# Attention and expert feed-forward on one core: all PV matmuls of a batch in one burst, one step later

## The chip, the cores and the metric

The kernel runs on one core of a Trainium2 chip. Its time is device time in microseconds (us), taken over several executions; the median of the kernel before is 320.15 us (three runs, 320.01 to 320.23). One further execution was profiled, and it has a time of its own, 316.99 us.

## The reference, cut to what matters

`x` and `ctx` are 16 batches of 128 rows by 128 columns. Attention has 16 heads of 8 columns and two softmaxes for each head:

```python
q1, q2 = qh @ wq1, qh @ wq2          # per head, from layernorm(x)
k1, k2 = kh @ wk1, kh @ wk2          # per head, from ctx
s1, s2 = q1 @ k1.T / sqrt(8), q2 @ k2.T / sqrt(8)
attn = softmax(s1) - gain * softmax(s2)
o = attn @ vp                        # the PV product
o = (o - mean(o)) / sqrt(var(o) + EPS)   # per head, 8 columns
x = x + o.reshape(B, S, D) @ wo.T
# then a mixture of 8 experts, the best 2 for each row:
x = x + sum over chosen e of share_e * (silu(xn @ w1s[e]) @ w2s[e])
```

## The kernel before, in words

**Stages.** After a start-up of about 33 us the attention runs as 16 steps, one for each batch, up to about 203 us; then 39 tiles of 128 rows go through their experts, and the results are gathered, weighted and stored. There is no scheduler: each engine has its own list of instructions, written out by hand in the function `step` of each engine's block, and each engine works through its list strictly in that order. Counting semaphores hold an instruction back until what it needs is there, and all that stands behind it on the same engine waits with it. Tensors live in fixed buffers: scores of the maxima pass go to two PSUM banks (`p_max`), scores of the softmax pass to two others (`p_mix`), the PV product to one (`p_v`).

**One step of TensorE (lines 725 to 790).** Step i finishes batch i's softmax scores, finds the row maxima of batch i+1, and projects batch i+2:

- `turn_max(i)` at the end of step i-1 (L624) turns the row maxima that VectorE found. VectorE copies them (`keep_max`, L1083) and SyncE copies them by DMA into the query buffer `u_t` (`place_max`, L339); `score_mix(i, 0)` waits for that copy. I let a step begin at this `turn_max`.
- `maxima(0)`, `maxima(1)` (L619): scores of batch i+1 for the row maxima. They need the keys of batch i+1, which four DMAs (L349) copy from `k_t` to `k_p` in the step before.
- `turn_x(i+2)` (L583, L584): the next input and context are transposed; ScalarE copies them out (L894).
- `mix(i-1, 2)`, `mix(i-1, 3)` (L643): PV groups 2 and 3 of batch i-1. A group is four matmuls of 128x32 weights, each on its own 32 output partitions; a float32 matmul shows as two instructions, so a burst of two groups shows as x16.
- `project(i+2)` (L588, L589): q and v of batch i+2. VectorE then splits and copies them (`split_q` L1062 and L1064, `keep_v` L1070).
- Then eight `score_mix(i, h)` (L632), each followed by an exponential on ScalarE (L909) that writes the probabilities `prob`, and between them `maxima(2)` to `maxima(7)`, the key and query transposes (L595, L607), the normalisation of batches i-1 and i-2 (L652, L657, L661). Just ahead of `score_mix(i, 6)` stand `mix(i, 0)` and `mix(i, 1)`, PV groups 0 and 1 of this step's own batch.
- `score_max(b, k)` waits until the maximum of `k-2` has been found, since it writes that PSUM bank again.

**One step of VectorE (lines 1299 to 1335).** `find_max` (L1077) reduces each `p_max` bank: 0 and 1, then `split_q`, `keep_v`, the residual and its statistics for batch i-2, then 2, 3, 4, then `divide(i-1)` (L1091 to L1094), then 5, 6, 7 and `keep_max`. In steps 6 to 8 and 10 to 14 the routing to the experts (`route`, short instructions on small tiles) is threaded between the maxima; steps 6, 10 and 13 also transpose and gate rows on TensorE (`turn_rows`, `gate`).

**Buffers that the change touches.** `prob` is one buffer of 128 x 4 x 4 x 256 floats; `exp(b, h)` (L906) waits for `mixed >= b`, that is for the PV product of batch b-1. `y_sb` holds attention's result plus the input until the end; `xc_sb` holds the centred input, read for the last time when batch b is normalised on GpSimd (L500) some steps ahead. At the end of step 14 VectorE writes the list of expert tiles (`tiles_ready`), and SyncE then starts the loads for the experts (L392).

Of the kernel before, what the change touches and what calls it, by code (L numbers as in the profile page):

```python
# [31 lines left out]
B, S, D = 16, 128, 128  # L32
H, HD = 16, 8
NT = 2
Q = 4
G = H // Q
R = 32
LIVE = 3
HALF = Q // 2
# [61 lines left out]
def after(eng, semaphore, count):  # L101

    if not isinstance(count, int) or count > 0:
        eng.wait_ge(semaphore, count)


def build(nc, x, ctx, wq1, wk1, wq2, wk2, wv, wo, gain, gate_w, w1s, w2s,
          c_weights, c_routing, c_tiles,
          slots, results, out):
    with ExitStack() as stack:  # L110
        def sb(name, shape, dt=F32):
            return stack.enter_context(nc.sbuf_tensor(name, shape, dt))

        def pb(name, shape):
            return stack.enter_context(nc.psum_tensor(name, shape, F32))

        def sem(name):
            return stack.enter_context(nc.semaphore(name))
# [3 lines left out]
        ctx_sb = sb("ctx_sb", [128, B, D])  # L122
        xc_sb = sb("xc_sb", [128, B, D])
        sq_sb = sb("sq_sb", [128, B, D])
        y_sb = sb("y_sb", [128, B, D])
        col = sb("col", [128, 6, B])
        stats = sb("stats", [128, 6])
        root = sb("root", [128, 4])
# [35 lines left out]
        v_pad = [sb(f"v_pad{u}", [128, Q, Q * (R + HD)]) for u in range(LIVE)]  # L164
# [2 lines left out]
        u_t = [sb(f"u_t{u}", [128, G, NT, S], F32R) for u in range(LIVE)]  # L167
        nmax = sb("nmax", [128, Q, G, NT])
        nmax_t = sb("nmax_t", [Q * G * NT, S], F32R)
        prob = sb("prob", [128, G, Q, NT * S])  # L170
        o_sb = sb("o_sb", [128, NT * S])
        rden = sb("rden", [128, NT, H])
        o1 = sb("o1", [128, H, HD - 1])
# [48 lines left out]
        p_v = pb("p_v", [128, 512])  # L222
# [34 lines left out]
        mix_scored = sem("mix_scored")  # L257
        exp_done = sem("exp_done")
        mixed = sem("mixed")
# [55 lines left out]
        def _(sp):  # L315
# [47 lines left out]
            def read_entries(j):  # L363

                count = min(AHEAD, (N_FIRST if j < N_FIRST else N_TILE) - j)
                tiles, k = (tiles_first, j) if j < N_FIRST else (tiles_last, j - N_FIRST)
                sp.load(entry[:2 * count], tiles[0:1, 2 * k:2 * k + 2 * count])
                return count
# [21 lines left out]
                    sp.dma_start(slots[bass.ds(row, T), :], zeros[:, 0:ROW]).then_inc(padded, 16)  # L390

            sp.wait_ge(tiles_ready, 1)  # L392
            count = read_entries(0)
            for k in range(count):
                load_up(k, k)
# [172 lines left out]
        def _(pe):  # L568
# [67 lines left out]
            def mix(b, u, g):  # L636

                pe.wait_ge(exp_done, 8 * b + 2 * g + 2)
                if g == 0:
                    pe.wait_ge(v_kept, b + 1)  # L640
                    after(pe, mix_kept, b)
                for q in range(Q):
                    m = nc.tensor.matmul(p_v[R * q:R * q + R, 0:256], v_pad[u][:, q, R * g:R * g + R], prob[:, g, q, :],  # L643
                                         start=(g == 0), stop=(g == G - 1))
                if g == G - 1:
                    m.then_inc(mixed, 1)
# [78 lines left out]
            def step(i, u, tail=True, tail2=True, more=True, most=True):  # L725
# [3 lines left out]
                def maxima(k):  # L729
                    if more:  # L730
                        score_max(i + 1, v, k)
# [6 lines left out]
                if i in GATED_AT:  # L738
                    turn_rows(GATED_AT[i])
                if tail:  # L740
                    mix(i - 1, (u + 2) % LIVE, 2)
                    mix(i - 1, (u + 2) % LIVE, 3)
                if most:
                    project(i + 2)
                score_mix(i, u, 0)
# [29 lines left out]
                maxima(5)  # L775
                score_mix(i, u, 5)
                maxima(6)
                mix(i, u, 0)
                mix(i, u, 1)
                score_mix(i, u, 6)  # L780
                maxima(7)
                if most:
# [9 lines left out]
            for i in range(B):  # L792
                step(i, i % LIVE, tail=i >= 1, tail2=i >= 2, more=i < B - 1, most=i < B - 2)
# [73 lines left out]
        def _(act):  # L867
# [37 lines left out]

            def exp(b, h):  # L906
                act.wait_ge(mix_scored, 8 * b + h + 1)
                after(act, mixed, b)
                nc.scalar.activation(prob[:, h // 2, HALF * (h % 2):HALF * (h % 2) + HALF, :].rearrange("p k n -> p (k n)"),  # L909
                                     p_mix[h % 2][:, :], ACT.Exp).then_inc(exp_done, 1)  # L910

            def head_scale(b):
# [605 lines left out]
```

## Time and profile before

| | |
|---|---|
| median of three runs | 320.15 us |
| the profiled execution, its own time | 316.99 us |
| its span, first to last instruction | 315.0 us |
| mean granted TensorE clock, share of full speed | 0.955 |
| attention steps 0 to 14 | 33.06 to 191.64 us of the span |
| a step without routing or gating | 10.08 us |

The profile is that of one execution. The span is shorter than the execution's own time by 2 us that lie around it. The page's row of granted clock shows full speed in every slice from 39 to 205 us, so durations of the attention steps after step 0 are at one clock.

### The profile page before, as it was taken

The page shows a single profiled execution, that of the slowest core. Times are in us where ns is not written, and L with a number is a line of the kernel's source. Part 1 is how long each engine was busy: PE and PEld are TensorE (multiplying, and loading weights), DVE is VectorE, ACT ScalarE, POOL GpSimd, SP SyncE. Part 2 cuts the span into 40 slices and gives each one's busy share as a digit, 9 for nine tenths or more (in the row PEclk, how much of TensorE's full clock was granted, in tenths as well). Part 3 has the DMA queues.
Part 4 walks back from the last instruction along what each step waited for, and adds up shares of the span by engine and source line. Part 5 has one row for each costly group of instructions (what it writes and reads, how often), then busy time and mean ns, then how long its engine had stood idle before and what let it go on. Part 6 is the DMA issues. An engine that isn't in the chain of part 4 may idle for free.

```text
span 315.0 us, 6891 instructions
## 1 busy us (share of the span) xinstructions
PE 261.0 (83%) x2020; PEld 207.8 (66%) x2020; DVE 191.3 (61%) x580; ACT 169.7 (54%) x399; POOL 130.2 (41%) x246
## 2 busy tenths in 40 slices
PE   0586799999999899999999887679998899999600
PEld 0464666776677567767776654359997899999500
DVE  6258858787887898868987979516720211111236
ACT  2223458776786686777776855543333333333324
POOL 5321204324331432475543546602477764444400
PEclk9999799999999999999999999958999999999955
DMA  4991011101110111111201210523767886675076
GB/s 107 297 286 33 2 37 36 37 16 24 37 34 3 39 33 29 27 47 44 63 10 37 53 37 27 178 75 101 184 181 201 237 233 183 180 200 147 9 217 182
DMA packets 40789, 30.75 MB, mean 98 GB/s; under 512 B 5157, under 2 KB 34603, under 8 KB 40754
## 3 DMA queue, kind: packets, MB, share of 16 engines
q1 hardware_dynamic: 38482, 26.11, 32.6%
q0 software_dynamic: 2272, 4.22, 3.8%
q8 instruction: 17, 0.28, 0.4%
q14 instruction: 18, 0.15, 0.2%
HBM read 19.60 MB, written 6.71 MB: 84 GB/s over the span
## 4 chain that ended last, share of the span: by engine, by line
PE 56%; DVE 11%; DMA 10%; issue 5%; SPq 5%; ACT 3%; POOL 3%; POOLq 0%; DVEq 0%
PE p_mix L815 11%; PE p_max L619 7%; PE p_v L643 6%; DVE nmax L1077 6%; PE p_b L826 5%; PE p_mix L632 5%; PE p_v L826 5%; DMA k_p<-k_t 4%; PE p_x L588 3%; SPq L349 2%; PE p_b L661 2%; POOL slots L515 2%; PE p_k L595 2%; DMA ctx_sb<-results 2%; PE p_max L798 1%
## 5 line engine op out<-in xcount | busy, mean ns | idle before, releaser
L1077 DVE TENSOR_REDUCE nmax<-p_max 128x4 f32<-128x512 f32 x128 | 85.1, 681 | 7.4 <-PE p_max L619 6.3
L909 ACT ACTIVATE prob<-p_mix 128x512 f32<-128x512 f32 x128 | 73.4, 595 | 19.1 <-PE p_mix L632 17.6
L632 PE MATMUL p_mix<-u_t,k_p 128*128 128x256 f32 x256 | 56.4, 311 | 2.1 <-DMA u_t<-nmax_t 1.9
L619 PE MATMUL p_max<-k_p,u_t 128*128 128x512 f32 x128 | 54.1, 447 | 3.9 <-DMA k_p<-k_t 2.2
L999 ACT ACTIVATE hid_t<-p_mix 128x512 f32<-128x512 f32 x39 | 23.3, 597 | 51.5 <-PE p_mix L815 51.5
L558 POOL DMA_INDIRECT results<-ys,dest x39 | 38.3, 983 | 28.9 <-DVE dest L1420 21.6
L632 PEld LDWEIGHTS p_mix<-u_t,k_p 128*128 128x128 f32 x256 | 42.0, 192 | 12.5 <-ACT prob L909 7.6
L815 PE MATMUL p_mix<-xs_t,w 128*128 128x128 f32 x312 | 45.5, 291 | 0.7 <-issue 0.7
L815 PEld LDWEIGHTS p_mix<-xs_t,w 128*128 128x128 f32 x312 | 39.4, 198 | 3.1 <-issue 1.1
L515 POOL DMA_INDIRECT slots<-rows_x,slot x32 | 31.9, 998 | 9.6 <-issue 7.6
L643 PE MATMUL p_v<-prob,v_pad 128*32 128x256 f32 x512 | 34.5, 385 | 0.0
L619 PEld LDWEIGHTS p_max<-k_p,u_t 128*128 128x128 f32 x128 | 23.7, 195 | 8.5 <-DVE nmax L1077 3.2
L472 POOL TENSOR_TENSOR u_x<-u_x,zero 128x256 fp32r<-128x256 f32 x16 | 9.8, 613 | 40.2 <-DVE u_x L1062 40.2
L478 POOL TENSOR_TENSOR od<-o 128x112 f32<-128x112 f32 x14 | 5.9, 423 | 46.7 <-DVE o L1094 46.7
L826 PE MATMUL p_v<-w_all,hid_t 128*128 x160 | 21.4, 277 | 0.0
L643 PEld LDWEIGHTS p_v<-prob,v_pad 128*32 128x32 f32 x512 | 13.2, 109 | 12.1 <-issue 6.0
L826 PE MATMUL p_b<-w_all,hid_t 128*128 x152 | 20.3, 276 | 0.0
L826 PEld LDWEIGHTS p_v<-w_all,hid_t 128*128 128x128 f32 x160 | 19.7, 194 | 0.2
L1427 DVE COPY ys<-p_b 128x128 f32<-128x128 f32 x19 | 5.5, 291 | 23.2 <-PE p_b L826 23.2
L1062 DVE CAST u_x<-p_x 128x256 fp32r<-128x256 f32 x16 | 6.8, 423 | 20.0 <-PE p_x L589 20.0
L826 PEld LDWEIGHTS p_b<-w_all,hid_t 128*128 128x128 f32 x152 | 18.5, 192 | 0.2
L1427 DVE COPY ys<-p_v 128x128 f32<-128x128 f32 x20 | 5.8, 290 | 20.9 <-PE p_v L826 20.9
(192 smaller groups left out, 430.5 us busy)
## 6 DMA issues: line engine op xcount, KB each, us to landing
w<-in_L_ffn_w1s_dram SPq DMA_DIRECT2D x39, 256.0 KB, 3.3
k_p<-k_t SPq DMA_DIRECT2D x64, 64.0 KB, 2.1
xs<-slots SPq DMA_DIRECT2D x39, 64.5 KB
w_all<-in_L_ffn_w2s_dram SPq DMA_DIRECT2D x8, 256.0 KB, 5.3
x_sb<-results SPq DMA_DIRECT2D x4, 256.0 KB, 4.6
ctx_sb<-results SPq DMA_DIRECT2D x4, 256.0 KB, 5.1
out_dram<-y_sb SPq DMA_DIRECT2D x4, 256.0 KB, 2.4
x_sb<-in_x_dram SPq DMA_DIRECT2D x1, 768.0 KB
```

The lines of the kernel that those rows point to most:

```text
L472: nc.gpsimd.tensor_tensor(rows[:, :, HD:2 * HD], rows[:, :, 0:HD].bitcast(F32), zero[:, :].unsqueeze(2).broadcast_to([128, NT * H, HD]), A ...
L515: nc.gpsimd.indirect_dma_start(slots, bass.IndirectOffsetOnAxis(slot[:, c, b:b + 1], 0), rows_x[:, c, b, :], None).then_inc(done, 16)
L558: nc.gpsimd.indirect_dma_start(results, bass.IndirectOffsetOnAxis(dest[u][:, :], 0), ys[u][:, :], None, bounds_check=last_result, oob_is_e ...
L619: nc.tensor.matmul(p_max[k % 2][:, :], u_t[u][:, g, t, :], k_p[u][:, g, :, :].rearrange("p q s -> p (q s)"), start=True, stop=True).then_i ...
L632: m = nc.tensor.matmul(p_mix[h % 2][:, 256 * k:256 * k + 256], k_p[u][:, h // 2, HALF * (h % 2) + k, :], u_t[u][:, h // 2, :, :].rearrange ...
L643: m = nc.tensor.matmul(p_v[R * q:R * q + R, 0:256], v_pad[u][:, q, R * g:R * g + R], prob[:, g, q, :], start=(g == 0), stop=(g == G - 1))
L815: m = nc.tensor.matmul(p_mix[u][:, T * c:T * c + T], w1[w][:, 128 * c:128 * c + 128], xs_t[u][:, :], start=True, stop=True)
L826: m = nc.tensor.matmul(p_y[:, 0:D], hid_t[u][:, c, :], w2_all[:, bass.ds(e, 1), c, :].rearrange("p e d -> p (e d)"), start=(c == 0), stop= ...
L909: nc.scalar.activation(prob[:, h // 2, HALF * (h % 2):HALF * (h % 2) + HALF, :].rearrange("p k n -> p (k n)"), p_mix[h % 2][:, :], ACT.Exp ...
L999: nc.scalar.activation(hid_t[u][:, :, :].rearrange("p c s -> p (c s)"), p_mix[u][:, :], ACT.Silu).then_inc(silu_done, 1)
L1077: nc.vector.tensor_reduce(nmax[:, :, k % G, k // G], p_max[k % 2][:, :].rearrange("p (n s) -> p n s", s=S), AX.X, ALU.max, negate=True).th ...
L1427: nc.vector.tensor_copy(ys[u][:, :], (p_v, p_b)[j % 2][:, 0:D]).then_inc(ys_kept, 1)
```

## The change

All four PV groups of a batch stand in one burst in the next step, where groups 2 and 3 stood; only the last batch keeps its old order. `prob` has two buffers, used by turns, and `exp(b, h)` waits for the PV product of batch b-2 instead of b-1. `y_sb` becomes another name for `xc_sb`. SyncE gets one more wait ahead of the first expert loads.

```diff
-        y_sb = sb("y_sb", [128, B, D])
+        y_sb = xc_sb
-        prob = sb("prob", [128, G, Q, NT * S])
+        prob = [sb(f"prob{u}", [128, G, Q, NT * S]) for u in range(2)]
...
             sp.wait_ge(tiles_ready, 1)
+            sp.wait_ge(mix_scored, 8 * (B - 2))
             count = read_entries(0)
...
                 for q in range(Q):
-                    m = nc.tensor.matmul(p_v[R * q:R * q + R, 0:256], v_pad[u][:, q, R * g:R * g + R], prob[:, g, q, :],
+                    m = nc.tensor.matmul(p_v[R * q:R * q + R, 0:256], v_pad[u][:, q, R * g:R * g + R], prob[b % 2][:, g, q, :],
                                          start=(g == 0), stop=(g == G - 1))
...
                 if tail:
-                    mix(i - 1, (u + 2) % LIVE, 2)
-                    mix(i - 1, (u + 2) % LIVE, 3)
+                    for g in range(G):
+                        mix(i - 1, (u + 2) % LIVE, g)
                 if most:
                     project(i + 2)
                 score_mix(i, u, 0)
...
                 score_mix(i, u, 5)
                 maxima(6)
-                mix(i, u, 0)
-                mix(i, u, 1)
+                if i == B - 1:
+                    mix(i, u, 0)
+                    mix(i, u, 1)
                 score_mix(i, u, 6)
                 maxima(7)
...
             def exp(b, h):
                 act.wait_ge(mix_scored, 8 * b + h + 1)
-                after(act, mixed, b)
-                nc.scalar.activation(prob[:, h // 2, HALF * (h % 2):HALF * (h % 2) + HALF, :].rearrange("p k n -> p (k n)"),
+                after(act, mixed, b - 1)
+                nc.scalar.activation(prob[b % 2][:, h // 2, HALF * (h % 2):HALF * (h % 2) + HALF, :].rearrange("p k n -> p (k n)"),
                                      p_mix[h % 2][:, :], ACT.Exp).then_inc(exp_done, 1)
```

On TensorE, in the first half of a step without gating, from `turn_max` to `project`, the program before has:

```order
L624 MATMUL p_x<-weights_c,nmax 32x128
L619 MATMUL p_max<-k_p,u_t 128x512 x2
L583 MATMUL p_x<-weights_c,xn 128x128
L584 MATMUL p_x<-weights_c,ctx_b 128x128
L643 MATMUL p_v<-prob,v_pad 32x256 x8
L588 MATMUL p_x<-qk_w,xt 128x256
L589 MATMUL p_x<-v_w,xt 128x128
```

and now, one line further down in the file:

```order
L625 MATMUL p_x<-weights_c,nmax 32x128
L620 MATMUL p_max<-k_p,u_t 128x512 x2
L584 MATMUL p_x<-weights_c,xn 128x128
L585 MATMUL p_x<-weights_c,ctx_b 128x128
L644 MATMUL p_v<-prob,v_pad 32x256 x16
L589 MATMUL p_x<-qk_w,xt 128x256
L590 MATMUL p_x<-v_w,xt 128x128
```

The PV burst ahead of `project` has grown from 8 matmuls to 16 (an `x8` of this listing shows as x16 in the profile). In the second half of the same step, from `maxima(5)` to the next `turn_max`, the program before has:

```order
L619 MATMUL p_max<-k_p,u_t 128x512
L632 MATMUL p_mix<-u_t,k_p 128x256 x2
L619 MATMUL p_max<-k_p,u_t 128x512
L643 MATMUL p_v<-prob,v_pad 32x256 x8
L632 MATMUL p_mix<-u_t,k_p 128x256 x2
L619 MATMUL p_max<-k_p,u_t 128x512
L607 MATMUL p_k<-weights_c,u_x 128x128 x4
L632 MATMUL p_mix<-u_t,k_p 128x256 x2
L624 MATMUL p_x<-weights_c,nmax 32x128
```

and now:

```order
L620 MATMUL p_max<-k_p,u_t 128x512
L633 MATMUL p_mix<-u_t,k_p 128x256 x2
L620 MATMUL p_max<-k_p,u_t 128x512
L633 MATMUL p_mix<-u_t,k_p 128x256 x2
L620 MATMUL p_max<-k_p,u_t 128x512
L608 MATMUL p_k<-weights_c,u_x 128x128 x4
L633 MATMUL p_mix<-u_t,k_p 128x256 x2
L625 MATMUL p_x<-weights_c,nmax 32x128
```

The eight PV matmuls between `maxima(6)` and `score_mix(6)` are gone from there.

## Rows read from the trace of the kernel before

**Rows 1.** The page: instructions of each engine; the chain by engine; a DMA queue.

```profile
PE 261.0 (83%) x2020; PEld 207.8 (66%) x2020; DVE 191.3 (61%) x580; ACT 169.7 (54%) x399; POOL 130.2 (41%) x246
...
PE 56%; DVE 11%; DMA 10%; issue 5%; SPq 5%; ACT 3%; POOL 3%; POOLq 0%; DVEq 0%
...
q8 instruction: 17, 0.28, 0.4%
```

**Rows 2.** Timeline of TensorE, step 9: start, duration, line, shape, count, idle before.

```profile
126.77 0.27 PE L624 MATMUL p_x<-weights_c,nmax 128*32 128x128 f32 x1 [0.20 <-DVE nmax L1077]
126.90 0.71 PE L619 MATMUL p_max<-k_p,u_t 128*128 128x512 f32 x2
...
127.78 1.07 PE L643 MATMUL p_v<-prob,v_pad 128*32 128x256 f32 x16
128.78 0.70 PE L588 MATMUL p_x<-qk_w,xt 128*128 128x256 f32 x2
...
133.35 0.48 PE L619 MATMUL p_max<-k_p,u_t 128*128 128x512 f32 x1
...
133.91 0.39 PE L619 MATMUL p_max<-k_p,u_t 128*128 128x512 f32 x1
134.23 1.07 PE L643 MATMUL p_v<-prob,v_pad 128*32 128x256 f32 x16
135.23 0.50 PE L632 MATMUL p_mix<-u_t,k_p 128*128 128x256 f32 x2
135.57 0.40 PE L619 MATMUL p_max<-k_p,u_t 128*128 128x512 f32 x1
...
136.85 0.27 PE L624 MATMUL p_x<-weights_c,nmax 128*32 128x128 f32 x1 [0.20 <-DVE nmax L1077]
```

**Rows 3.** Timeline of VectorE in the same step.

```profile
129.74 0.42 DVE L1062 CAST u_x<-p_x 128x256 fp32r<-128x256 f32 x1 [0.75 <-PE p_x L589]
...
134.38 1.28 DVE L1077 TENSOR_REDUCE nmax<-p_max 128x4 f32<-128x512 f32 x2
136.01 0.69 DVE L1077 TENSOR_REDUCE nmax<-p_max 128x4 f32<-128x512 f32 x1 [0.35 <-PE p_max L619]
```

**Rows 4.** Timeline of TensorE, step 15: a PV burst of one group.

```profile
199.62 0.64 PE L643 MATMUL p_v<-prob,v_pad 128*32 128x256 f32 x8
```

**Rows 5.** Timeline of VectorE, step 7, around its last two maxima.

```profile
114.72 0.69 DVE L1077 TENSOR_REDUCE nmax<-p_max 128x4 f32<-128x512 f32 x1
115.32 0.27 DVE L1208 TENSOR_TENSOR run<-run 128x40 f32<-128x40 f32 x1
115.51 0.68 DVE L1077 TENSOR_REDUCE nmax<-p_max 128x4 f32<-128x512 f32 x1
```

**Rows 6.** DMA from 70.6 to 74.1 us: queue, packets, MB, share; issues, median landing.

```profile
q8 instruction: 1, 0.02, 2.0%
...
k_p<-k_t SPq DMA_DIRECT2D x2, 64.0 KB, 2.7
```

**Rows 7.** DMA from 81.0 to 83.2 us.

```profile
k_p<-k_t SPq DMA_DIRECT2D x2, 64.0 KB, 2.0
```

**Rows 8.** Timeline of TensorE: the first `maxima(0)` after steps 0, 3, 6, 9, 12.

```profile
44.08 0.47 PE L619 MATMUL p_max<-k_p,u_t 128*128 128x512 f32 x1 [0.36 <-DMA k_p<-k_t]
74.08 0.47 PE L619 MATMUL p_max<-k_p,u_t 128*128 128x512 f32 x1 [0.24 <-DMA k_p<-k_t]
106.36 0.47 PE L619 MATMUL p_max<-k_p,u_t 128*128 128x512 f32 x1 [0.59 <-DMA k_p<-k_t]
137.21 0.47 PE L619 MATMUL p_max<-k_p,u_t 128*128 128x512 f32 x1
169.62 0.47 PE L619 MATMUL p_max<-k_p,u_t 128*128 128x512 f32 x1 [0.51 <-DMA k_p<-k_t]
```

**Rows 9.** Timeline of TensorE: the first `score_mix` of steps 14 and 15.

```profile
184.02 0.51 PE L632 MATMUL p_mix<-u_t,k_p 128*128 128x256 f32 x2 [0.62 <-DMA u_t<-nmax_t]
...
194.17 0.51 PE L632 MATMUL p_mix<-u_t,k_p 128*128 128x256 f32 x2 [1.27 <-DMA u_t<-nmax_t]
```

## The prediction

> **What bounds the kernel now.** I read the page's chain first: TensorE carries 56% of it [rows 1], and inside the attention nearly all of that is steps of one shape. So I read one step as a timeline, TensorE first. From `turn_max` at 126.77 to the next at 136.85 it takes 10.08 us, and TensorE's only shown waits in it are 0.20 us for the last maximum [rows 2]. That looks like "TensorE is the bound, so fewer drains on TensorE is a gain". VectorE's timeline of the same step says more. It waits 0.75 us, until 129.74, for the projection; that is the only wait shown on it until 136.01, where the last maximum waits 0.35 us for its scores [rows 3]. So a step has two halves with different limits:
>
> - From `turn_max` (126.77) to the projection (128.78) TensorE alone sets the time, and VectorE stands and waits for it.
> - From there to the next `turn_max` both engines run almost full, side by side. TensorE is late by 0.35 us at the end; take TensorE's work away and VectorE is the limit almost at once.
>
> The change takes TensorE work out of the second half and puts it into the first.
>
> **What is added in the first half.** Two more groups stand ahead of `project`. A burst of two groups (x16) lasts 1.07 us [rows 2], one of one group (x8) 0.64 [rows 4]: eight instructions add 0.43 us, so sixteen add 0.86. The upper bound is a whole burst from its start to that of `project`, 127.78 to 128.78, 1.00 us [rows 2]; since the added groups follow others of their kind I take 0.86. Nothing hides it: `project`, the wait of `split_q` for it, and all later maxima of the step stand behind it in order. Steps 1 to 13 have a `project`, so 13 x 0.86 = 11.2 us. In steps 14 and 15 there is none, and the first `score_mix` there already waits 0.62 and 1.27 us for the copy of the maxima [rows 9]. That hides the 0.86 in step 15 and most of it in step 14: 0 to 0.24 us, I take 0.
>
> **What is removed in the second half.** From `maxima(6)` at 133.91 to `maxima(7)` at 135.57 are 1.66 us with the burst; the same pair without one, 133.35 to 133.91, takes 0.56 [rows 2]. So TensorE loses 1.10 us of work here, 0.24 more than it gains above. What of it comes back is decided by the last maximum. Its scores may be written when maximum 5 is found: that one starts at 134.38 and lasts about 0.68, so it ends at 135.06. A released TensorE instruction follows about 0.15 later (maximum 7 ends at 136.70, `turn_max` starts at 136.85), and scores to maximum took 135.57 to 136.01, 0.44. So the last maximum can start at 135.06 + 0.15 + 0.44 = 135.65 instead of 136.01: 0.36 us come back [rows 2, 3]. VectorE itself, with maxima 0.60 apart, is free at about 135.6 as well.
>
> In steps with routing even that is not there. In step 7 the maxima start at 114.72 and 115.51, and 0.69 + 0.27 us less an overlap fill the time between them: VectorE has no gap [rows 5]. I take 0 for steps 6 to 8 and 10 to 13, with 0.36 as the other end. That leaves steps 1, 2, 4 and 5 here, 4 x 0.36 = 1.4 us, and steps 0, 3 and 9 below.
>
> **A second effect, on late keys.** The first `maxima` of the steps that follow steps 0, 3, 6, 9 and 12 wait for `k_p<-k_t` [rows 8]. In an undisturbed step that matmul starts 0.13 us after `turn_max` (126.77 to 126.90 [rows 2]), ahead of the end that `turn_max` is shown with, so the loss is the idle time shown plus 0.14: 0.50, 0.38, 0.73 and 0.65 us in four of them; in step 9 it is 137.21 - 136.85 - 0.13 = 0.23. The late copies land 2.7 us after issue in the median of their last two, and a packet of queue 8, "instruction", runs beside them [rows 6]; an undisturbed pair takes 2.0 and has none [rows 7]. Of the 14 key copies from batch 2 on, six are late like this, and all six have that packet within their last 3 to 4 us (the sixth is in step 13); of the eight others none has. The 17 such packets of the page go with TensorE: matmuls and weight loads are 4,040 of the 6,891 instructions, about 240 to a packet, while no other engine has 600 [rows 1]. And the six start during the PV burst of the second half or just behind it, where sixteen loads and sixteen matmuls are issued in 1 us. So I read them as tied to a place in TensorE's program. The change moves 32 instructions from before that place to behind it, which is into the next step's first half; TensorE then reaches the same count only about when it issues the next `turn_max`, and the keys have landed by then.
>
> The Trainium skill, "Runtime: NRT & Kernel Launch", section "Instruction fetch mechanics", says that an engine's program is refilled in blocks of 256 instructions by a DMA queue of its own; 17 packets of 0.28 MB agree with that [rows 1].
>
> If the keys come in time, each of these steps gets back its loss, and in steps 0, 3 and 9 also the 0.36 us of the last maximum, which late keys would otherwise hide: 0.86 + 0.74 + 0.73 + 0.59 + 0.65 = 3.6 us. The other end is 0, if the packets stay where they are. Step 13's late keys bring nothing: step 14 waits for the copy of the maxima, which counts from `turn_max`. I take 3.6, because all six lie at the moved burst.
>
> **Edits at no cost.** The second buffer of probabilities: `exp(b, 0)` stands behind `score_mix(b, 0)`, which on TensorE stands behind the whole PV product of batch b-1, in both orders. The wait it relaxes was never the last one, so it brings nothing; it costs nothing, since the same exponentials run. `y_sb` in the place of `xc_sb`: same shapes, same instructions. SyncE's new wait asks for the scores of batch 13, done in step 13; the list of tiles that it already waits for is written at the end of step 14, so the new wait is over when it is reached.
>
> **The sum.** 11.2 - 1.4 - 3.6 = +6.2 us. The profiled execution took 316.99 us (span 315.0 and 2.0 around it), so it would take 323.2; the median of the runs stands 3.16 above it, which gives 326.3.
>
> **The rivals.**
>
> - *Keys stay late.* The packets still fall into the key copies, by a run-ahead of TensorE's queue that I can't see, or into others. Then only 1.4 us return: +9.8, or +10.0 with step 14's remainder; 330.1. For it: the packets' distances are uneven. Against: six of six at the burst.
> - *TensorE alone bounds, and the change is faster.* If VectorE is not really tied to the projection, each step saves the 0.24 us of one change between 32-column and full-width work: 15 x 0.24 = 3.6 us, 316.5; with the keys in time as well, 3.6 more, 312.9. It decides from the point where VectorE has 0.5 us or more to spare between projection and last maximum beside the 0.35 it shows. For it: TensorE has 56% of the chain. Against: VectorE's 0.75 us wait for the projection, and no other until the end [rows 3].
> - *It evens out.* All of the 0.86 us comes back in each step; 320.2. VectorE would need 0.86 us of idle time in the second half, and it shows 0.35.
>
> The Trainium skill, "TensorEngine Tiling (Array Packing)", section "Key Properties", says that a change of tiling mode drains TensorE; the trace agrees, as the matmul pair behind the burst takes 0.50 us (135.23). By that rule alone one burst in place of two is a gain, which is the faster rival.
>
> **How the numbers follow.** Forecast (a longer first half, keys in time) 0.65; keys stay late 0.22; TensorE alone 0.07; it evens out 0.06. About 0.2%, 0.64 us, is what a measurement of this kernel can tell from no change. The first two cases lie wholly above that: with 0.01 of the last one, slower 0.88; within 0.2% the other 0.05 of it; faster 0.07. The range: at the low end the seven routed steps also return 0.36 each (2.5 us), which gives 323.8, and I go to 323.4 for step 0, whose copy was later than its loss; at the high end the keys stay late with step 14's remainder, 330.1, and I go to 330.6 because the burst may cost up to 1.00. That leaves out the third and fourth case, and a little at each side.
>
> **What would show it.** In the profile after: a PV burst of x32 of about 1.9 us ahead of L589; VectorE's wait for the projection grown from 0.75 to about 1.6 us; a quiet step of about 10.6 us instead of 10.08, a routed one 0.9 longer; the wait of `turn_max` for the last maximum grown from 0.20 to 0.6 us or more; `maxima(0)` not waiting for `k_p` after steps 0, 3, 6, 9 and 12. A step shorter than 10.08 us with VectorE's wait still 0.75 would refute the first term; late keys in the same steps, the third.

## The result, and the profile after

The changed kernel takes 330.1 us (median of four runs, 328.27 to 330.82), the kernel before beside it 320.12 (320.01 to 320.23): 1.0309 times as long, 95% interval 1.0257 to 1.036, or 10.0 us more. The forecast was 326.3 with a range of 323.4 to 330.6. The direction and the first term of the sum came as forecast; the time came out at the place of the first rival, "keys stay late" (330.1). That it came so close is in part luck: two errors of about 1.5 us cancel, as the part on the prediction shows. The profiled execution took 329.83 us.

The page of the changed kernel: the counts of instructions, the chain by engine, the queue of instruction packets, to set beside [rows 1].

```profile
PE 265.2 (81%) x2020; PEld 213.8 (65%) x2020; DVE 190.5 (58%) x580; ACT 168.2 (51%) x399; POOL 130.2 (40%) x246
...
PE 51%; DVE 15%; DMA 10%; issue 6%; SPq 5%; ACT 4%; POOL 3%; POOLq 0%; DVEq 0%
...
q8 instruction: 17, 0.28, 0.4%
```

Each engine runs as many instructions as before. In the chain TensorE has fallen from 56% to 51% and VectorE risen from 11% to 15%. Now the same quiet step, step 9, first TensorE's timeline, against [rows 2].

```profile
133.32 0.27 PE L625 MATMUL p_x<-weights_c,nmax 128*32 128x128 f32 x1 [0.29 <-DVE nmax L1079]
...
134.43 1.93 PE L644 MATMUL p_v<-prob,v_pad 128*32 128x256 f32 x32
136.30 0.70 PE L589 MATMUL p_x<-qk_w,xt 128*128 128x256 f32 x2
...
141.42 0.40 PE L620 MATMUL p_max<-k_p,u_t 128*128 128x512 f32 x1
141.66 0.40 PE L633 MATMUL p_mix<-u_t,k_p 128*128 128x256 f32 x2
142.64 0.50 PE L620 MATMUL p_max<-k_p,u_t 128*128 128x512 f32 x1 [0.58 <-DVE nmax L1079]
...
144.01 0.27 PE L625 MATMUL p_x<-weights_c,nmax 128*32 128x128 f32 x1 [0.20 <-DVE nmax L1079]
```

The step takes 144.01 - 133.32 = 10.69 us instead of 10.08. The burst lasts 1.93 us, and the projection starts 2.98 us after `turn_max` instead of 2.01. In the second half the burst is gone, and where it stood TensorE now waits 0.58 us for VectorE, ahead of the scores of maximum 7. VectorE's timeline of the step, against [rows 3]:

```profile
137.26 0.42 DVE L1064 CAST u_x<-p_x 128x256 fp32r<-128x256 f32 x1 [1.72 <-PE p_x L590]
...
139.13 0.69 DVE L1079 TENSOR_REDUCE nmax<-p_max 128x4 f32<-128x512 f32 x1
...
141.90 1.97 DVE L1079 TENSOR_REDUCE nmax<-p_max 128x4 f32<-128x512 f32 x3
```

The wait for the projection has grown from 0.75 to 1.72 us, and the last three maxima run as one piece: the 0.35 us wait of maximum 7 is gone. The list of waits (total us, times, longest) has the wait for the projection over the whole span, first for the kernel before, then for the changed one, 12.8 us more:

```profile
DVE u_x L1062 <- PE p_x L589: 20.0, 14, 6.9
```

```profile
DVE u_x L1064 <- PE p_x L590: 32.8, 16, 7.4
```

The chain of waits of the same step (start, us, what) shows who sets the time in which half:

```profile
134.50 1.86 PE p_v L644 x32
136.37 0.63 PE p_x L589 x2
...
138.86 0.25 PE p_max L620
139.11 0.02 issue
139.13 0.69 DVE nmax L1079
139.83 0.09 DVE moments L1152
139.91 0.60 DVE nmax L1079 x2
...
141.98 1.90 DVE nmax L1079 x3
143.88 0.14 issue
144.01 0.27 PE p_x L625
```

Up to maximum 2, at 139.13, it is TensorE, but for 0.29 us of ScalarE's copy for `project_out`; from there on it is VectorE alone. The chain of the same step of the kernel before runs over TensorE to the end and has VectorE only at the last maximum:

```profile
134.30 1.00 PE p_v L643 x16
135.30 0.43 PE p_mix L632 x2
135.74 0.25 PE p_max L619
...
136.01 0.70 DVE nmax L1077
...
136.85 0.27 PE p_x L624
```

So the 1.00 us burst left a half where taking it away brought only 0.35 us, because VectorE sets the rest, and most of it (0.86 us) was added to a half where TensorE was the only limit.

The third term of the forecast shows in the first `maxima(0)` after steps 0, 3, 6, 9 and 12, against [rows 8]:

```profile
45.31 0.47 PE L620 MATMUL p_max<-k_p,u_t 128*128 128x512 f32 x1 [0.87 <-DMA k_p<-k_t]
...
76.95 0.47 PE L620 MATMUL p_max<-k_p,u_t 128*128 128x512 f32 x1 [0.35 <-DMA k_p<-k_t]
...
111.33 0.47 PE L620 MATMUL p_max<-k_p,u_t 128*128 128x512 f32 x1 [0.70 <-DMA k_p<-k_t]
...
144.25 0.47 PE L620 MATMUL p_max<-k_p,u_t 128*128 128x512 f32 x1
...
179.51 0.47 PE L620 MATMUL p_max<-k_p,u_t 128*128 128x512 f32 x1 [0.82 <-DMA k_p<-k_t]
```

The keys are still late, and the steps lose more by it than before. From `turn_max` to `maxima(0)` behind steps 0, 3, 6, 9 and 12 there are 1.14, 0.62, 0.97, 0.23 and 1.09 us, against 0.63, 0.51, 0.86, 0.36 and 0.78 before, and behind step 5 now 0.56 instead of 0.12. The copies themselves are about as slow as before, but the key transposes stand behind the projection and start 0.94 us later in the step, while the step is only 0.58 us longer: keys of an undisturbed quiet step land 0.51 us ahead of the next `turn_max` instead of 0.86. The packet of queue 8 lies in the copies' time as in [rows 6]; this is the DMA view from 73.8 to 77 us:

```profile
q8 instruction: 1, 0.02, 1.7%
...
k_p<-k_t SPq DMA_DIRECT2D x1, 64.0 KB, 3.1
```

From `turn_max(0)` to `turn_max(14)` the attention takes 157.77 us (33.95 to 191.72) against 147.90 before (33.06 to 180.96): +9.87, near the timed difference of 10.0. The clock is no part of it: from `turn_max(1)` to `turn_max(14)` the granted clock was 1.00 in both kernels, and there the difference is +10.04. Step 0 alone had 0.84 before and 1.00 after, and is 0.17 us shorter. The profiled executions are 12.8 us apart because that of before was 3.2 us below its median; of the surplus outside these steps 0.9 us lie ahead of `turn_max(0)` and 2.1 behind `turn_max(14)`.

### The profile page after: what moved, and what is told of

The parts are those of the page before. It is cut to its first block, busy times and chain, and to the rows that moved or that the text cites. A ratio compares the mean times of both kernels' runs of the same rounds, so it can differ in the third digit from the quotient of the medians.

```text
span 327.9 us, 6884 instructions
## 1 busy us (share of the span) xinstructions
PE 265.2 (81%) x2020; PEld 213.8 (65%) x2020; DVE 190.5 (58%) x580; ACT 168.2 (51%) x399; POOL 130.2 (40%) x246
## 4 chain that ended last, share of the span: by engine, by line
PE 51%; DVE 15%; DMA 10%; issue 6%; SPq 5%; ACT 4%; POOL 3%; POOLq 0%; DVEq 0%
PE p_mix L817 11%; DVE nmax L1079 8%; PE p_v L644 7%; PE p_max L620 5%; PE p_b L828 5%; PE p_v L828 5%; DMA k_p<-k_t 4%; PE p_x L589 3%; SPq L349 3%; PE p_b L662 2%; POOL slots L516 2%; PE p_k L596 2%; PE p_mix L633 2%; DMA slots<-zeros 1%; DMA ctx_sb<-results 1%
## 5 line engine op out<-in xcount | busy, mean ns | idle before, releaser
L911 ACT ACTIVATE prob<-p_mix 128x512 f32<-128x512 f32 x128 | 71.9, 595 | 9.7 <-PE p_mix L633 8.1
L620 PE MATMUL p_max<-k_p,u_t 128*128 128x512 f32 x128 | 56.5, 467 | 13.3 <-DVE nmax L1079 10.1
L633 PE MATMUL p_mix<-u_t,k_p 128*128 128x256 f32 x256 | 55.1, 306 | 0.8 <-DMA u_t<-nmax_t 0.6
L633 PEld LDWEIGHTS p_mix<-u_t,k_p 128*128 128x128 f32 x256 | 43.1, 192 | 6.4 <-ACT prob L911 1.9
L817 PE MATMUL p_mix<-xs_t,w 128*128 128x128 f32 x312 | 46.3, 294 | 0.7 <-issue 0.6
L817 PEld LDWEIGHTS p_mix<-xs_t,w 128*128 128x128 f32 x312 | 40.3, 202 | 3.1 <-issue 1.2
L644 PE MATMUL p_v<-prob,v_pad 128*32 128x256 f32 x512 | 32.9, 397 | 0.0
L479 POOL TENSOR_TENSOR od<-o 128x112 f32<-128x112 f32 x14 | 5.8, 416 | 47.0 <-DVE o L1096 47.0
L644 PEld LDWEIGHTS p_v<-prob,v_pad 128*32 128x32 f32 x512 | 15.3, 112 | 11.7 <-issue 3.6
L828 PE MATMUL p_b<-w_all,hid_t 128*128 x152 | 21.0, 283 | 0.0
```

Of the source, the lines that this page charges most:

```text
L620: nc.tensor.matmul(p_max[k % 2][:, :], u_t[u][:, g, t, :], k_p[u][:, g, :, :].rearrange("p q s -> p (q s)"), start=True, stop=True).then_i ...
L633: m = nc.tensor.matmul(p_mix[h % 2][:, 256 * k:256 * k + 256], k_p[u][:, h // 2, HALF * (h % 2) + k, :], u_t[u][:, h // 2, :, :].rearrange ...
L817: m = nc.tensor.matmul(p_mix[u][:, T * c:T * c + T], w1[w][:, 128 * c:128 * c + 128], xs_t[u][:, :], start=True, stop=True)
L828: m = nc.tensor.matmul(p_y[:, 0:D], hid_t[u][:, c, :], w2_all[:, bass.ds(e, 1), c, :].rearrange("p e d -> p (e d)"), start=(c == 0), stop= ...
L911: nc.scalar.activation(prob[b % 2][:, h // 2, HALF * (h % 2):HALF * (h % 2) + HALF, :].rearrange("p k n -> p (k n)"), p_mix[h % 2][:, :], ...
```

## The experiments

Each ratio is to the kernel before, on the same chip. "Maximum 2" is the start of VectorE's third `find_max` of a step; quiet steps are those without gating or routing. A table behind the experiments sets them side by side.

**Buffers or order?** `e1_buffers` is the kernel before with the changed kernel's buffers and waits (two `prob`, `y_sb = xc_sb`, the relaxed wait of `exp`, SyncE's wait) and the old order; `e2_order` has the new order and everything else as before.

```diff
 e2_order:
-                    mix(i - 1, (u + 2) % LIVE, 2)
-                    mix(i - 1, (u + 2) % LIVE, 3)
+                    for g in range(G):
+                        mix(i - 1, (u + 2) % LIVE, g)
...
-                mix(i, u, 0)
-                mix(i, u, 1)
+                if i == B - 1:
+                    mix(i, u, 0)
+                    mix(i, u, 1)
```

> The order of before, with everything else of the change: two buffers of probabilities, the relaxed wait of the exponentials, attention's result in the place of the centred input, SyncE's new wait. Theory (the order alone costs: a longer first half of each step): 320.1 us, no change within 0.6. Rival (the buffers, their addresses or the waits cost): a good part of the 10 us shows here, 323 or more.

> The order of the change alone: one burst of four PV groups ahead of the projection, one buffer of probabilities, the old waits. Theory: 330 us, as the changed kernel, within 1. Rival (buffers and waits cost): nearer to 320 than to 330. It also says whether the second buffer is needed for this order at all: if the exponentials' wait for the PV product binds, this is slower than 330.

Measured: the buffers 321.36 us, ratio 1.0046 (1.0011 to 1.0082), with quiet steps of 10.07 us as before; the order 331.34, ratio 1.0349 (1.0263 to 1.0435, which holds the changed kernel's 1.0309), with quiet steps of 10.65 as after. The order alone makes the loss, and it doesn't need the second buffer. The 0.4% of the buffers isn't in the quiet steps. In the profiled execution of `e1_buffers` other keys are late: behind step 5 (0.51 us from `turn_max` to `maxima(0)`) and no longer behind step 12, with TensorE's order as before. So the order alone does not settle which keys are late.

**How much is moved.** `e3_one_group` moves one group of the two: bursts of three groups ahead of the projection and of one in the second half.

```diff
-                    mix(i - 1, (u + 2) % LIVE, 2)
-                    mix(i - 1, (u + 2) % LIVE, 3)
+                    for g in range(1, G):
+                        mix(i - 1, (u + 2) % LIVE, g)
...
-                mix(i, u, 1)
+                if i == B - 1:
+                    mix(i, u, 1)
```

> Before, with one PV group instead of two moved from the second half of a step to the next step's first half (bursts of three and of one). Theory (VectorE lets the first 0.36 us of TensorE's later work come back in a quiet step, and nothing in a step with routing): the first half grows by 0.43 us, a quiet step (1 to 5, 9) by only 0.08, a routed one (6 to 8, 10 to 13) by 0.43: 6 x 0.08 + 7 x 0.43 = +3.5, 323.6 us. Rival 1 (each moved group costs the same): +5.0, 325.1. Rival 2 (TensorE's total alone counts, which stays as it was): 320.1.

Measured: 323.5 us, ratio 1.008 (1.0037 to 1.0124), so 2.6 us more (1.2 to 4.0), about a quarter of the whole change for half of its work. The quiet step is 10.16 us: maximum 2 comes 0.44 us later, which is one more group (1.07 less 0.64, [rows 2, 4]), and 0.35 returns. The return is used up by the first group; the second is paid in full (in the changed kernel maximum 2 comes another 0.50 us later, and nothing more returns).

**Only the projection's wait?** `e4_around_project` has two groups ahead of the projection and two right behind it.

```diff
                 if tail:
-                    for g in range(G):
-                        mix(i - 1, (u + 2) % LIVE, g)
+                    mix(i - 1, (u + 2) % LIVE, 0)
+                    mix(i - 1, (u + 2) % LIVE, 1)
                 if most:
                     project(i + 2)
+                if tail:
+                    mix(i - 1, (u + 2) % LIVE, 2)
+                    mix(i - 1, (u + 2) % LIVE, 3)
```

> The changed kernel with PV groups 0 and 1 ahead of the projection and groups 2 and 3 right behind it. VectorE gets the projection as early as before the change, but the scores for maximum 2 still stand behind all four groups. Theory (all of TensorE's work up to maximum 2 counts, not the projection's wait alone): no gain, 330 to 333 us, the more since a second break between 32-column and full-width work costs about 0.24 us a step. Rival (it is VectorE's wait for the projection that costs): 320 to 323.

Measured: 333.46 us, ratio 1.0384 (1.0293 to 1.0475), which the times alone don't tell from the change itself (`e2_order` has 1.0263 to 1.0435 beside it); but its step 2 takes 10.99 us against 10.65. VectorE's timeline in step 2:

```profile
57.41 0.42 DVE L1067 CAST u_x<-p_x 128x256 fp32r<-128x256 f32 x1 [1.08 <-PE p_x L590]
...
58.51 0.28 DVE L1075 COPY v_pad<-p_x 128x112 f32<-128x112 f32 x1 [0.21 <-PE p_v L644]
59.82 0.29 DVE L1147 TENSOR_TENSOR xc_sb<-p_b,x_sb 128x128 f32<-128x128 f32 x1 [1.03 <-PE p_b L662]
```

The projection is back at 2.08 us after `turn_max`, and VectorE now waits 1.03 us for `project_out`, which stands behind the second burst and which the residual needs ahead of maximum 2. So not the projection alone but all that TensorE does ahead of maximum 2 counts.

**A lighter VectorE.** `e5_before_light` and `e6_after_light` are the two kernels with each maximum taken over the first half of the keys only, which shortens 128 instructions of VectorE and leaves TensorE's work as it is.

```diff
-p_max[k % 2][:, :].rearrange("p (n s) -> p n s", s=S), AX.X, ALU.max,
+p_max[k % 2][:, :].rearrange("p (n s) -> p n s", s=S)[:, :, 0:S // 2], AX.X, ALU.max,
```

> Before, with every maximum taken over the first half of the keys only (VectorE reads 256 of 512 columns of each bank; the softmax then subtracts a smaller number, so this part of the computation is changed). It takes about 0.27 us off each of the 128 maxima. Theory (TensorE is late by 0.35 us at the end of a step, VectorE right behind it): the maxima no longer limit the second half, and TensorE's own work does, 9.74 us of a 10.08 us step: 0.2 to 0.3 us a step, 316 to 318 us. Rival (VectorE is off the path): 320.

> The changed kernel with the same lighter maxima. Theory (the change costs because VectorE's run of maxima cannot start before the projection and then sets the second half): with the run 1 us shorter TensorE is the limit in both orders, and the one break between 32-column and full-width work that the change saves, 0.24 us a step, shows: 313 to 316 us, at least as fast as the lighter kernel before. Rival (the long burst, or late keys, cost in themselves): still about 10 us slower than the lighter kernel before, 326 or more.

Measured: 311.8 us (ratio 0.9707, 0.966 to 0.9755) and 322.06 (1.0028, 0.9984 to 1.0071). The first gained more than expected (316 to 318 us); its step 2 lost 0.40 us instead of 0.2 to 0.3, and for the rest of the difference no place is shown. The second expectation failed: the new order is still 10.3 us behind. The two halves of step 2 tell why. From maximum 2 to the next `turn_max` the old order takes 4.82 us and the new 3.89: nearly the whole burst comes back, as the theory said. But maximum 2 starts 6.29 us after `turn_max` instead of 4.84. The lists of waits of the two, old order first:

```profile
PE p_max L619 <- DMA k_p<-k_t: 5.3, 7, 1.4
```

```profile
PE p_max L620 <- DMA k_p<-k_t: 11.4, 10, 1.9
```

With VectorE out of the way, TensorE waits for the keys ten times. The key transposes, too, stand behind the projection in TensorE's order, and from them to the landing of the keys are 5.24 us when nothing disturbs. The longer first half delays them as well. The chain of step 2 of `e6_after_light` runs from the first maxima over the burst (1.86 us), the projection, `project_out` and the key transposes to the keys' copy and the next first maxima; VectorE is not on it.

**The late keys.** `e7_before_pad` and `e8_after_pad` are the two kernels with waits at the head of TensorE's program for what is there already; 128 are written, the trace has 64 instructions more. They shift what follows in TensorE's instruction count and do no work.

```diff
+            for _ in range(128):
+                pe.wait_ge(preset, 1)
             pe.wait_ge(wprep, 5)
```

> Before, with 64 instructions that only wait for something long done put at the head of TensorE's program, where it waits 9 us for weights in any case. Theory (keys are late where a packet of the instruction queue falls beside their copies, and that packet belongs to a count of TensorE's instructions): the packets come 64 instructions earlier in a step, out of the copies' last 3 us in steps 0, 3, 6, 9, 12 and 13; up to 3 us less, 317 to 319 us, and other steps may be hit instead. Rival (late keys belong to the third key buffer or to the step): the same steps late, 320.

> The changed kernel with the same 64 instructions ahead. Theory: keys in time after steps 0, 3, 6, 9 and 12, 3 to 4 us less than the changed kernel, 326 to 327.5 us, what the prediction forecast. Rival: 330.

Measured: 318.9 us (ratio 0.9958, 0.9924 to 0.9991) and 327.49 (1.0218, 1.0179 to 1.0258). In both, the late keys are largely others than without the added instructions: in the old order those after steps 4, 6, 7 and 10 (0.77, 0.53, 0.79 and 1.22 us from `turn_max` to `maxima(0)` instead of 0.12), and those after 0, 3, 9 and 12 come within 0.12 us of their time; in the new order those after 6, 10 and 13, and those after 0, 3 and 12 within 0.14. In the old order the packets have moved along: those of steps 4, 7 and 10 start 1.9, 1.9 and 1.4 us before the step's end, and steps 0, 3, 9 and 12 have none in their last 3 us. So TensorE's instruction count has a say in which keys are late, though `e1_buffers` shows that something else has one too. The second time is the expected one (326 to 327.5 us), but not for the expected reason alone: keys after steps 10 and 13 became late instead, and the attention in the profile is 1.5 us shorter (156.24 us). What lateness costs in all is not shown by the times: in the old order the late keys moved rather than went, its attention in the profile was not shorter (149.72 us against 147.90, 1.03 of the surplus in step 0, where the granted clock was 0.69 on average, part of it at the lower level), and 0.4% is little more than the other uncertainties.

**Keys earlier.** `e10_before_early`, `e11_after_early` and `e9_light_early` (from `e6_after_light`) move the key transposes of the steps without gating or ranking right behind the projection, and ScalarE's copy ahead of `keep_norm`.

```diff
                 if most:
                     project(i + 2)
+                if most and i not in GATED_AT and i not in RANKED_AT:
+                    turn_keys(i + 2)
                 score_mix(i, u, 0)
...
-                if most and i not in GATED_AT and i not in RANKED_AT:
-                    turn_keys(i + 2)
                 maxima(2)
```

> The order after the change with maxima over the first half of the keys only (as in the light run of it, 322.1 us), and in the steps without gating or ranking the four key transposes moved from behind score_mix(1) to right behind the projection, ScalarE's copy of them ahead of the exponentials. Theory (the longer first half also delays the keys, and their copy, 5.2 us, is what the light run waited for): the key transposes come about 1.0 us earlier, the first maxima no longer wait for keys in steps 2 to 5, quiet steps fall from 10.2-10.7 to 9.6-9.9 us, and the time to 315 to 317.5 us. Rival (the keys only follow, and TensorE and VectorE still set these steps): steps stay at 10.2 or more, 321 to 323 us.

> The kernel before with the key transposes right behind the projection in the steps without gating or ranking, and nothing else changed. Theory (late keys cost the kernel before 0.86 us after step 0, 0.74 after step 3 and 0.59 after step 9; after steps 6 and 12 nothing is moved): 2.2 us less, about 318.0 to 318.5 us, with quiet steps unchanged at 10.07 us. Rival 1 (the late keys only hide another wait): 320.1 to 320.5 us. Rival 2 (ScalarE's earlier copy of the keys delays the first exponentials and the steps get longer): 321 us or more.

> The changed kernel with the same move of the key transposes. Theory (VectorE sets its steps at 10.65 us; the keys are late after steps 0, 3, 5 and 9 by 1.0, 0.5, 0.4 and 0.1 us): 2 us less than the changed kernel, 327.5 to 328.5 us, quiet steps unchanged at 10.65 us, and about 10 us more than the kernel before with the same move. Rival (the keys' loop also lengthened the quiet steps): quiet steps below 10.5 us and 325 us or less.

Measured: 323.4 us (ratio 1.0069, 1.0017 to 1.0122), 322.85 (1.0068, 1.0036 to 1.0101) and 334.12 (1.0432, 1.0371 to 1.0492). All three theories failed, with one reason in common. The keys do come in time: `maxima(0)` starts 0.12 us after `turn_max` behind steps 0 and 3 in both orders. But ScalarE now copies the keys first and `keep_norm` behind them, and `project_out` comes late. In `e10_before_early`, step 4, TensorE and VectorE:

```profile
79.96 0.49 PE L661 MATMUL p_b<-o_w,on_t 128*128 128x128 f32 x2 [0.27 <-ACT on_t L922]
```

```profile
80.48 0.29 DVE L1142 TENSOR_TENSOR y_sb<-p_b,x_sb 128x128 f32<-128x128 f32 x1 [0.71 <-PE p_b L661]
```

`project_out` starts 4.23 us after `turn_max` (75.73) instead of 3.65, maximum 2 starts at 5.28 instead of 4.84, and the quiet step takes 10.50 instead of 10.07. It is the burst's cost again, made by another instruction: what delays maximum 2 by 0.44 us delays the step by 0.43. The time is that of the second rival, which named ScalarE's earlier copy; the exponentials that it named start 0.56 us later as well, but the chain to maximum 2 goes through `project_out` and the residual. In `e11_after_early`, step 4, which had late keys in the changed kernel (11.04 us against 10.65), takes 11.09 us, and steps 3 and 5 take 11.08: the 0.39 us of the late keys is gone, and 0.43 is paid in every quiet step.

In `e9_light_early` a further loop shows. TensorE, then VectorE, in step 4, at a granted clock of 1.00:

```profile
74.24 0.30 PE L584 MATMUL p_x<-weights_c,xn 128*128 128x128 f32 x1 [0.55 <-POOL xn L501]
```

```profile
79.18 0.29 DVE L1144 TENSOR_TENSOR xc_sb<-p_b,x_sb 128x128 f32<-128x128 f32 x1 [0.72 <-PE p_b L662]
```

The input's transpose waits for GpSimd, whose list has the sum behind the division and its squares (L479, L481), the splitting of the keys and the normalised input in a row; the sum waits for VectorE's division behind maximum 4, which waits for `project_out`, the burst and that same transpose of the step before. The loop is as long as the step, 10.65 us. That it was also the limit in some steps of `e6_after_light` I read from the traces alone; no run took it away without moving something else.

**The other direction.** `e12_later_groups` has the changed kernel's buffers, groups 0 and 1 in their own step as before, and groups 2 and 3 behind `maxima(3)`; the key transposes fill the place ahead of the projection.

```diff
-                if tail:
+                if tail and not most:
                     mix(i - 1, (u + 2) % LIVE, 2)
                     mix(i - 1, (u + 2) % LIVE, 3)
+                if most and i not in GATED_AT and i not in RANKED_AT:
+                    turn_keys(i + 2)
                 if most:
                     project(i + 2)
...
+                if tail and most:
+                    mix(i - 1, (u + 2) % LIVE, 2)
+                    mix(i - 1, (u + 2) % LIVE, 3)
+                    maxima(4)
+                    score_mix(i, u, 3)
+                    turn_mix(i - 1)
```

> The other direction, with the changed kernel's buffers: groups 0 and 1 stay in the second half of their own step as in the kernel before, and groups 2 and 3 of batch i-1 move from ahead of the projection to behind maxima(3). The key transposes fill the place between the input transposes and the projection; VectorE's copy of v (keep_v) stands behind maximum 4, ScalarE's copy of the PV product behind exponential 2. The early-keys runs have shown that project_out must not be delayed, and here it is not. Theory (VectorE pays for all that stands ahead of the projection and of project_out, and for little of what stands behind maximum 2): the projection starts about 1.7 to 1.8 us after turn_max instead of 2.01, split_q about 0.2 us earlier, the keys are in time in the quiet steps, quiet steps take 9.75 to 9.95 us instead of 10.07, and the time is 315 to 318 us. Rival 1 (TensorE alone bounds, and its work and its changes of tile are the same): quiet steps 10.0 to 10.1 us, 318.5 to 320.5 us. Rival 2 (the later PV product makes its transpose and the division late): quiet steps 10.3 us or more, over 322 us.

Measured: 331.42 us, ratio 1.0314 (1.0258 to 1.0371). The theory failed, and the second rival has the size but not the cause. The projection starts at 1.67 us and maximum 2 at 4.60, 0.24 earlier, as expected. But from there to the next `turn_max` step 2 takes 6.51 us instead of 5.23. The chain of step 9:

```profile
139.81 1.00 PE p_v L644 x16
140.81 0.45 PE p_max L620
...
141.90 0.28 DVE v_pad L1080
142.17 0.14 issue
142.31 0.63 PE p_x L608 x4
...
143.63 1.00 PE p_v L644 x16
144.63 0.43 PE p_mix L633 x2
145.06 0.25 PE p_max L620
145.31 0.02 issue
145.34 0.70 DVE nmax L1087
```

The division is not in it. Both bursts are, each with its full 1.00 us, and so is the copy of v that I had put behind maximum 4 and for which the query transposes (L608) wait. In the second half the old order had no room on TensorE for another burst.

**Side by side.** Step 2 of each kernel, from the starts of `turn_max`, of the third `find_max` and of the next `turn_max`:

| kernel | PV groups ahead of maximum 2 / behind it | to maximum 2 | from there | step |
|---|---|---|---|---|
| before, e1 | 2 / 2 | 4.84 | 5.23 | 10.07 |
| e3 | 3 / 1 | 5.28 | 4.88 | 10.16 |
| after, e2 | 4 / 0 | 5.78 | 4.88 | 10.65 |
| e4 | 2 + 2 around the projection / 0 | 6.11 | 4.88 | 10.99 |
| e10 | 2 / 2, keys early | 5.28 | 5.22 | 10.50 |
| e11 | 4 / 0, keys early | 6.21 | 4.87 | 11.08 |
| e12 | 0 / 4 | 4.60 | 6.51 | 11.10 |
| e5, light maxima | 2 / 2 | 4.84 | 4.82 | 9.67 |
| e6, light maxima | 4 / 0 | 6.29 | 3.89 | 10.18 |

The second column of times has a floor: with no burst or one group behind maximum 2 it is 4.87 or 4.88 us whatever stands ahead, which is VectorE's work; with two groups TensorE sets it, at 5.22 or 5.23. With light maxima the floor falls to 3.89 or below, so it was VectorE's. In all rows but the last `maxima(0)` starts 0.12 to 0.16 us after `turn_max`; in e6 the keys make it 0.74. In the first column each group beyond two adds 0.44 to 0.50; below two, the copy of the transposed input sets it, and two groups less bring only 0.24.

## Why the prediction came out as it did

- **The first half.** Forecast 0.86 us more in each step with a projection. Measured 0.94 in step 2 (projection 2.01 to 2.95, maximum 2 4.84 to 5.78). The burst itself gives 0.86 (1.86 against 1.00 in the chains), and in steps 8 and 12 the part up to maximum 2 grew by just that; the rest in step 2 is GpSimd, not counted in the forecast: in quiet steps the input's transpose comes 0.06 to 0.1 us later, since the normalised input ends later. In steps 14 and 15 nothing was forecast; step 14 grew by 0.20.
- **The second half.** Forecast 0.36 us back in quiet steps. Measured 5.23 to 4.88: 0.35. The working, from the last maximum's earliest start, was the right one. Steps 3 and 9 return it too, which the forecast had hidden behind late keys, and step 1 returns 0.50. In the routed steps 0 was forecast; steps 6, 8, 10 and 12 return 0.14 each, steps 7, 11 and 13 nothing.
- **The place of the new wait.** `turn_max` was to wait 0.6 us or more for the last maximum. It still waits 0.20; the scores of maximum 7, which stand ahead of it and need maximum 5, wait 0.58 instead. The sign to look for was named at the wrong instruction.
- **The late keys.** This step failed: forecast 3.6 us back, measured none. The keys after steps 0, 3, 6, 9 and 12 are late or on the edge as before, and those after step 5 as well; in steps 1 to 13 the starts of `maxima(0)` add up to 1.7 us more delay behind `turn_max` than before. That the longer first half also makes the keys later against the next step was in no case of the forecast. I took the packets as tied to the count of instructions that TensorE has executed. In step 3 the packet came at 724 executed TensorE instructions (matmuls, weight loads and waits) before and at 695 after: 29 earlier in the count, and near the same place of the step, 1.9 and 1.6 us before its end. So the packet kept its place in the step, not in the count. Why is not settled: with the order of before, in `e1_buffers`, a packet of step 5 came 110 instructions later (1062 against 952), so the count is not all. The runs with added instructions show that it matters, not how far TensorE's queue runs ahead. What spoke for the term, six of six at the burst, was a fit to one order of one program.
- **The sum.** With the third term at 0 the working gives 11.2 - 1.4 = +9.8, or 330.0; the profile has +9.87 in the attention and the timed difference is 10.0. The parts don't match so well. In steps 1 to 13 the part up to maximum 2 grew by 12.9 us, 1.7 more than forecast, about what the later `maxima(0)` add; the part behind it shrank by 2.8, 1.4 more than forecast; `e2_order` has the same two sums, 12.9 and 2.8. The range held the time because this case was kept as a rival with its own price, and because these two errors cancel: 0.5 us was all that it left above that price.
- **The faster rival.** The cost at a burst that it rested on is real: in the chains two bursts of 1.00 us became one of 1.86, and a score pair behind a burst takes 0.43 us there, the next pairs about 0.24; in `e4_around_project`, step 2, the pair behind the second burst takes 0.44. The Trainium skill, "TensorEngine Tiling (Array Packing)", section "Key Properties", says that a change of tiling mode drains TensorE, and the traces fit that. The sign that the prediction took for it, a pair of 0.50 us behind the burst, proves less: pairs behind transposes take 0.48 or 0.49 without a burst (129.46 and 129.81 in step 9 before). But TensorE's idle time in step 9 rose from 0.34 to 0.91 us: what the one burst saves lies where TensorE now waits for VectorE.
- **What I had not seen.** The forecast named one loop through the first half, that of VectorE's projection and maxima. The traces of the runs show three: that one with `project_out` and the residual in it (`e4_around_project`, `e10_before_early`), the keys' copies (`e6_after_light`) and GpSimd's normalised input (`e9_light_early`). So relieving VectorE did not help the new order: in `e6_after_light` the keys' loop sets step 2, and `e9_light_early`, where the keys of steps 2 to 5 come in time, is no faster. How the 10.3 us divide among the loops is not shown.

No order tried here beats the kernel before beyond doubt; the padded one, 318.9 us, is 0.4% below it without a shorter attention in its profile.

## What to carry to other kernels

Cut a step at the hand-over between two engines, here maximum 2, and ask for each side which engine sets it: work moved across the cut costs its full length on the one side and returns on the other only down to the second engine's floor. Before moving an instruction up in an in-order list, look at all engines that wait behind it, through the small ones too: `project_out` and a copy on ScalarE decided four of these twelve runs. A wait that coincides with one place of a program in a single trace is a candidate, and its gain belongs in the range, not in the sum. And a total that matches a forecast is no proof of its terms: read half by half, two of the terms here were off by about 1.5 us each, in opposite directions.

## What the runs showed of the hardware

The packets of the instruction queue take part in the DMA traffic that a kernel waits for. In the changed kernel a key copy with one in its last 3 to 4 us lands 5.9 to 6.75 us after the key transposes, one of a quiet step without such a packet 5.24, and `maxima(0)` waits up to 0.87 us for it. The Trainium skill, "Runtime: NRT & Kernel Launch", section "Instruction fetch mechanics", calls the cost of such a refill mostly hidden; in step 9 of both kernels, where such a packet falls, TensorE's idle time is all put down to VectorE and ScalarE, but in the changed kernel a step that waits for such a 64 KB copy starts its `maxima(0)` 0.1 to 1.0 us later, which is not hidden.

The clock can fall inside the attention as well: in step 10 of `e6_after_light`, TensorE was busy for 0.39 us of the 2.2 us from 135.5 to 137.7, waiting 1.88 us for late keys, and from 137.8 to 141.2 the granted clock was 0.50, the lower level, 1.2 GHz (the stretches as windows: length, busy times, granted clock, DMA):

```profile
137.80:141.20 3.40, 3.40 (x27) 2.07 (x29) 0.76 (x2) 0.98 (x2) 1.50 (x3) 0.50 0.12 39
135.50:137.70 2.20, 0.39 (x2) 0.38 (x3) 0.67 (x3) 1.06 (x4) 2.02 (x5) 1.00 0.20 42
```

That step took 14.64 us instead of the 11.74 of step 6, which has the same work at 1.00; 1.58 us of this are the later `maxima(0)` (2.15 us behind `turn_max` instead of 0.57), and the other 1.3 lie between it and the projection, where the clock was at the lower level. The steps of the table above are at a granted clock of 1.00.
